# A causal mask inside the score products of a macaron transformer block on eight cores

## The edit

The mask leaves `scores` as a product of its own and leaves the probabilities as a selection. Each group of 32 contraction rows now has 16 for data and 16 spare ones. In the spare rows of the queries stands `block_q` (written once by `fill_q`), in those of the keys stands `block_k` turned (`turn_v`, `place_v`, four copies of 128x1024 on ScalarE), so that the score product itself adds a large negative number where the key comes after the query. The product for keys before the diagonal block needs keys without these rows: `unmask_k` makes `kb_open` on GpSimd, four times. A `mix` unit of 512 columns becomes two products of 256. `clear_q`, `clear_k` and `make_mask` go. The units of a group are taken in the order diagonal, diagonal, open. `PATIENCE`, `AHEAD`, `PREFER` and `LOADED` have new values, so `plan()` gives another order for all of the kernel. The diff, without the lists of weights and the semaphores:

```diff
-COMBOS = [(0, 0, True), (1, 0, False), (1, 1, True)]
+COMBOS = [(0, 0, True), (1, 1, True), (1, 0, False)]
...
-            def make_mask():
...
+            def make_blocks():
...
+            def fill_q(b):
 
                 pool.wait_ge(xn_done, BATCH)
-                g.memset(qs[:, b].bitcast(F32), 0.0).then_inc(q_cleared, 1)
+                groups = qs[:, b].rearrange("p j h i r c -> p (j h i) r c")
+                g.memset(groups[:, :, :, 12:SPARE].bitcast(F32), 0.0)
+                g.tensor_copy(groups[:, :, :, SPARE:GRP], block_q[:].rearrange("p (a r c) -> p a r c", a=1, r=KVH)
+                              .broadcast_to((P, SUB * 2 * REP, KVH, SPARE))).then_inc(q_filled, 1)
...
+            def unmask_k(b, half):
+
+                bank_used(pool, "turn_k", b, half)
+                g.tensor_scalar(kb_open[:, b, half], kb[:, b, half, :, 0:P].bitcast(F32), data_rows[:, 0:1], None,
+                                ALU.mult).then_inc(k_opened, 1)
...
-            def causal(b, u):
-
-                hp, j = divmod(u, PER_HP)
-                bank_used(pool, "mix", b, u)
...
-                g.affine_select(out=v, in_=v, compare_op=ALU.is_ge, fill=0.0, base=0,
-                                pattern=pat, channel_multiplier=-1).then_inc(causal_done, 1)
...
+            def place_v(b, half):
+
+                act.wait_ge(vT_done, 1)
+                tiles = kb[:, b, half].rearrange("p r (t k) -> p (r t) k", t=SUB)
+                ins = s.copy(tiles, ps_of("turn_v")[:, 0:P].rearrange("p (a k) -> p a k", a=1).broadcast_to((P, KVH * SUB, P)))
...
             def scores(b, u):
...
-                pe.wait_ge(mask_made, 2)
                 bank_used(pe, "turn_q", b, u // PER_HP)
                 bank_used(pe, "turn_k", b, half)
+                if not diagonal:
+                    pe.wait_ge(k_opened, 2 * b + half + 1)
                 bank_free(pe, "scores", b, u)
                 o = ps_of("scores", b, u)[:].rearrange("p (r k) -> p r k", r=KVH)
-                if diagonal:
-                    t_.matmul(o, ident_b[:], mask_b[:], start=True, stop=False)
-                t_.matmul(o, q1[:, half, rep, qt * P:(qt + 1) * P], kb[:, b, half, :, kt * P:(kt + 1) * P],
-                          start=not diagonal, stop=True).then_inc(unit_filled, 1)
+                keys = kb[:, b, half, :, kt * P:(kt + 1) * P] if diagonal else kb_open[:, b, half]
+                t_.matmul(o, q1[:, half, rep, qt * P:(qt + 1) * P], keys, start=True, stop=True).then_inc(unit_filled, 1)
...
             def mix(b, u):
...
-                    ins = t_.matmul(o[:], kb[:, b, half, j, 0:P], q2[:, half, i0:i0 + 2, :], start=True, stop=True)
+                    pe.wait_ge(k_opened, 2 * b + half + 1)
+                    both = o[:].rearrange("p (i q) -> p i q", i=2)
+                    t_.matmul(both[:, :, 0:P], kb[:, b, half, j, 0:P], q2[:, half, i0:i0 + 2, 0:P], start=True, stop=True)
+                    ins = t_.matmul(both[:, :, P:2 * P], kb_open[:, b, half, j, :], q2[:, half, i0:i0 + 2, P:2 * P],
+                                    start=True, stop=True)
...
             def values(b, hp):
 
                 n, half = HPS * b + hp, hp // 2
-                pe.wait_ge(causal_done, (n + 1) * PER_HP)
+                bank_used(pe, "mix", b, (hp + 1) * PER_HP - 1)
```

More of the change, by code:

```diff
@@ L49 @@
 RSQRT_MAGIC, NEWTON = 0x5F3759DF, 3
-NEG = -1.0e30
+BLOCK = 2
+BLOCKS = P // BLOCK
+SPARE = GRP // 2
+FAR, NEAR = 2.0 ** 40, 2.0 ** -40
 SMALL = E + 2 * HD + 2 * HEADS
-COMBOS = [(0, 0, True), (1, 0, False), (1, 1, True)]
+COMBOS = [(0, 0, True), (1, 1, True), (1, 0, False)]
 S_UNITS = [(half, rep, c) for half in range(2) for rep in range(REP) for c in range(3)]
@@ L62 @@
 WARM_MATMUL = 0.215
-PATIENCE = 0.08
-AHEAD = (154.6, 54.4, 8.6, 21.3, 53.3, 802.6)
+PATIENCE = 0.02
+AHEAD = (142.21, -103.24, 15.76, -14.03, 866.63, 310.11)
 NO_LEAD = (0,) * 6
 PREFER = {
[L68 to L99, removed]
@@ new lines @@
+    "add_att": (-23.18, -70.7, -10.94, -3.37, 37.97, 177.6), "all_odds": (-103.19, 108.33, -55.46, 57.6, -1.6,
+    -15.92), "balance": (204.41, -64.57, 2.79, 14.72, 13.36, 41.72), "below_one": (-40.22, -1.58, 167.76, 73.17,
+    56.35, 0), "best_two": (101.62, 4.39, 9.42, -58.38, 38.47, 186.01), "choose": (0, 25.38, -29.16, 220.62, 70.78,
+    -73.4), "clear_v": (-0.97, -43.86, 29.21, -11.45, -20.94, 151.91), "collect": (22.53, 449.95, 0, 0, 62.39,
+    -92.37), "combine": (-1.74, -77.17, 7.53, 48.97, -57.37, -197.27), "compare": (9.87, -108.4, -138.25, -75.23,
@@ new lines @@
+    101.46, -5.38), "count": (-147.81, 240.18, 33.28, 21.99, -20.15, 186.11), "denominators": (-11.19, 27.48, 34.24,
+    -88.32, 29.74, -31.46), "down_proj": (-207.39, -27.33, 32.1, 4.77, -1098.8, -46.75), "exp": (-172.52, 5.82,
+    -200.65, 33.37, -15.11, -86.64), "fill_q": (63.05, 32.48, -77.33, -21.26, -5.9, -13), "gate_max": (-61.89,
+    49.47, 77.63, 0, -87.23, 76.19), "gate_proj": (-126.02, 0, -48.79, 59.03, 146.46, 53.44), "gate_tanh": (-107.98,
+    73.36, -2.81, -65.81, -17.16, -46.45), "gated_v": (-8.23, -32.66, 132.05, 79.89, 94.66, 68.11), "guess": (9.27,
@@ new lines @@
+    -19.85, 121.68, 69.07, 78, -221.65), "hidden": (54.99, 251.11, 68.75, 85.93, 140.52, 286.12), "inverse":
+    (-21.28, 13.16, 77.68, 0, 45.07, -112.41), "invert_two": (39.86, 141.46, -28.72, 151.91, 33.19, 173.08),
+    "keep_o": (-115.81, -116.57, -4.74, 50.31, -93.68, 0), "keep_qkv": (217.81, 210.67, 24.85, -36.66, 35.28, 4.43),
+    "less_max": (-1.14, 39.2, -30.89, -118.13, 14.2, -7.25), "load_table": (188.01, 21.87, 0, 43.79, 64.17, 72.13),
+    "logits": (-148.37, -60.77, -25.7, -44.94, 20.68, 46.48), "lower": (28.19, 121.89, -41.58, -37.7, 25.95,
@@ new lines @@
+    -28.45), "make_blocks": (132.76, -20.61, -216.86, -49.27, -29.67, -53.43), "make_gain": (101.72, 92.81, -46.14,
+    0, 61.43, 220.75), "make_ident": (191.54, 25.57, -59.98, 39.92, 0, -309.19), "make_lambda": (-8.5, 77.97,
+    -304.74, 35.85, -97.48, -9.82), "make_ranks": (96.21, -21.35, -82.4, 16.77, -19.76, -12.2), "make_rotary":
+    (61.01, 12.75, -59.64, -87.41, 58.67, -62.01), "mean_sq": (-189.82, 125.09, 37.04, 52.21, 82.31, 20.25), "mix":
+    (-164.06, 100.78, -35.27, 2.49, -84.82, 324.61), "moments": (-57.87, 477.19, -77.38, -59.39, 29.04, 61.88),
@@ new lines @@
+    "newton": (33.63, -41.77, -79.43, -20.61, -119.77, 216.97), "normalise": (-57.13, -76.9, -98.05, 0, -166.22,
+    -42.93), "normed": (-33.9, 122.09, 4.53, -109.46, 0.8, 16), "odds": (-34.41, -116.45, -179.26, 0, 52.29,
+    -29.37), "out_proj": (-32.15, 20.52, 7.55, -38.71, 21.13, -183.5), "place_k": (-32.6, 243.84, -35.9, -108.56,
+    -35.91, -3), "place_q": (-161.74, 200.32, -10.34, 21.06, 22.13, 130.2), "place_q2": (-53.95, 148.08, 9.7, 0,
+    37.9, 84.2), "place_v": (-141.69, 147.4, 21.19, 329.71, -64.61, 202.2), "power": (154.57, 120.62, 13.15, 17.38,
@@ new lines @@
+    10.59, -145.48), "project": (-147.13, -243.89, 7.44, 59.42, 68.79, 7.62), "raise_two": (-62.62, 76.73, -88.33,
+    -83.27, -38.6, -42.7), "rotate": (59.62, 58.75, -43.1, 313.14, -150.25, -120.72), "row_max": (0, 2.36, 92.76,
+    23.09, 17.48, 8.7), "scale_heads": (213.07, 108.56, -15.83, 31.43, 187.67, 48.93), "score_max": (34.94, -69.77,
+    -474.87, 153.73, 52.45, 192.14), "scores": (-98.75, 4.4, -36.04, 0.85, 299.36, 231.96), "shift": (91.25,
+    -191.72, 204.8, 44.23, 43.2, -6.14), "shift_hi": (24.22, 31.21, -110.19, 159.7, -101.84, -9.48), "silu": (0,
@@ new lines @@
+    66.98, 135.89, -9.3, 24.83, 66.22), "silu_mul": (-209.99, -72.72, -19.54, -137.27, -73.94, 182.18),
+    "split_att_hi": (-62, -47.91, 237.54, 7.94, 170.49, 18.62), "split_att_lo": (106.82, 138.93, -84.45, 0.26,
+    10.48, 51.25), "split_first_hi": (0, 5.65, -5.71, -6.05, 54.78, 32.36), "split_first_lo": (-1.57, -38.71,
+    -116.88, 17.56, 56.03, 51.35), "split_gate_hi": (33.1, 62.8, -53.24, -27.31, 0, -133.21), "split_gate_lo":
+    (34.97, 4.97, -29.49, 49.79, 323.04, 0), "split_hi": (-98.2, 29.68, -5, -40.45, -190.36, 129.61), "split_lo":
@@ new lines @@
+    (55.01, 101.89, 0.73, 80.72, 27.41, -29.13), "stack": (-34.92, 119.21, 79.53, 375.81, 261.37, -287.2),
+    "stack_hi": (-71.89, 1.15, -13.62, -299.34, 5.16, 19.24), "stats": (77.26, 245.6, 11.22, -211.56, 25.16, 62.97),
+    "sum_two": (-35.48, -38.04, 4.72, -16, 51.97, -121.25), "times_lambda": (-55.87, -48.06, -106.36, 0, -25.95,
+    -51.36), "turn_k": (-189.07, -20.99, -38, -0.3, -16.09, 267.68), "turn_o": (-139.1, 46.84, 0.72, -22.63, 53.22,
+    17.42), "turn_q": (-219.44, 24.34, -262.52, 3.14, 13.6, 83.52), "turn_q2": (-285.31, 149.78, 2.64, 399.7, 63.9,
@@ new lines @@
+    40.98), "turn_v": (-253.96, 41.84, -14.3, -247.21, 45.63, 44.8), "turn_x": (-119.4, 515.1, -94.52, 0, -403.42,
+    -37.8), "turn_ya": (-124.46, 55.31, 1.46, 234.67, 41.36, 4.11), "unmask_k": (72.34, -179.18, -236.53, -28.28,
+    -4.59, -159.72), "up_proj": (-143.56, 283.76, 207.23, -9.26, 28.71, 442.27), "values": (-67.89, 150.89, 56.04,
```

(99 more changed lines are left out.)

20 lines of the change are left out of this document (removed), and 7 rows, old and new, of the table PARTS.

## The program it belongs to

```python
def causal_attn(q, k, v, scale, mask):
    s = einsum('bhqd,bhkd->bhqk', q, k) * scale
    s = where(mask, s, finfo(s.dtype).min)
    return einsum('bhqk,bhkd->bhqd', softmax(s), v)

def attention(x):                       # S = 256, DIM = 128, 16 heads of 8, 4 key/value heads
    q, k, v = heads(x @ Wq.T), heads(x @ Wk.T), heads(x @ Wv.T) * sigmoid(heads(x @ Wg.T))
    q, k = rotary(rms_norm(q)) * q_gain, rotary(rms_norm(k))
    k, v = repeat(k, 4), repeat(v, 4)   # each head is cut in two halves of 4
    a1 = causal_attn(q[..., :4], k[..., :4], v[..., :4], 0.5, tril)
    a2 = causal_attn(q[..., 4:], k[..., 4:], v[..., 4:], 0.5, tril)
    return merge(concat([a1 - lam * a2, a1 + lam * a2])) @ Wo.T

def ffn(x):                             # 8 experts of 256, the best 2 by softmax(x @ gate_w), and one shared
    return sum(w[e] * ((silu(x @ w_gate[e]) * (x @ w_up[e])) @ w_down[e]) for e in range(8)) + shared(x)

x = x + 0.5 * ffn(layernorm(x))         # x: (16, 256, 128), float32
x = x + attention(layernorm(x))
x = x + 0.5 * ffn(layernorm(x))
```

## The kernel as it stood

| | |
|---|---|
| Executions, us | 164.98, 181.49, 181.16 |
| Span of the profiled execution, its slowest core, us | 163.2 |
| Spans of its eight cores, us | 161.8 to 163.2 |
| PE busy | 154.4 us, 95% |
| DVE busy | 127.3 us, 78% |
| ACT busy | 80.6 us, 49% |
| POOL busy | 48.7 us, 30% |
| Mask products, L1243 | 32, 387 ns each |
| Selections on probabilities, L655 | 48, 485 ns each |

### One profiled run, no edit

How to read it: one execution, slowest core, us unless ns; L and a number is a source line. 1 busy time by engine, 2 the same in 40 slices (tenths; PEclk the granted TensorE clock), 3 DMA queues, 4 the chain that set the end, 5 groups by cost and what they waited for, 6 DMA issues and landing times.

```text
span 163.2 us, 3533 instructions; the slowest of 8 cores (161.8 to 163.2 us)
## 1 busy us (share of the span) xinstructions
PE 154.4 (95%) x1174; PEld 129.2 (79%) x1174; DVE 127.3 (78%) x425; ACT 80.6 (49%) x158; POOL 48.7 (30%) x120
## 2 busy tenths in 40 slices
PE   6968999999999999889999999999999999999993
PEld 4657999998999965456575675677979999999992
DVE  1459899679489999999889779979658999845563
ACT  3345552132522364886998867774933135122210
POOL 3500279342150033864317425651420020000000
PEclk9999999999999999999999999999999999999999
DMA  4999300000000000000000000000000000010001
GB/s 60 202 329 269 126 0 2 0 4 2 0 4 2 2 0 0 4 0 0 0 6 0 0 0 4 0 0 4 0 2 2 4 0 0 4 32 0 4 0 32
DMA packets 2849, 4.49 MB, mean 28 GB/s; under 512 B 400, under 2 KB 1680, under 8 KB 2832
## 3 DMA queue, kind: packets, MB, share of 16 engines
q1 hardware_dynamic: 2832, 4.27, 9.5%
HBM read 4.01 MB, written 0.26 MB: 26 GB/s over the span
## 4 chain that ended last, share of the span: by engine, by line
PE 77%; DVE 10%; DMA 6%; issue 3%; SPq 2%; ACT 0%; DVEq 0%
PE bank L1191 19%; PE bank L1136 11%; PE bank L1138 10%; PE bank L1137 10%; DMA w_raw<-in_experts_dram 6%; PE bank L1270 5%; PE bank L1244 5%; PE bank L1255 4%; DVE mx L1038 4%; PE bank L1243 3%; PE bank L1258 2%; PE bank L1284 2%; PE bank L1219 2%; PE bank L1274 2%; DVE hid L933 2%
## 5 line engine op out<-in xcount | busy, mean ns | idle before, releaser
L1136 PE MATMUL bank<-x_hi,w_hi 128*128 128x256 f32 x144 | 44.5, 309 | 2.8 <-DVE w_lo L797 1.6
L1137 PE MATMUL bank<-x_hi,w_lo 128*128 128x256 f32 x144 | 40.4, 281 | 0.0
L1138 PE MATMUL bank<-x_lo,w_hi 128*128 128x256 f32 x144 | 40.4, 281 | 0.0
L1191 PE MATMUL bank<-w_raw,hid 128*128 128x128 f32 x288 | 38.0, 276 | 0.0
L1191 PEld LDWEIGHTS bank<-w_raw,hid 128*128 128x128 f32 x288 | 35.0, 191 | 0.4 <-DVE hid L933 0.4
L697 ACT ACTIVATE act_g<-bank 128x512 f32<-128x512 f32 x27 | 16.1, 598 | 36.7 <-PE bank L1138 32.0
L1038 DVE TENSOR_REDUCE mx<-bank 128x4 f32<-128x512 f32 x48 | 31.1, 682 | 3.0 <-PE bank L1244 2.9
L1136 PEld LDWEIGHTS bank<-x_hi,w_hi 128*128 128x128 f32 x144 | 27.2, 189 | 6.1 <-DVE hid L933 2.5
L655 POOL TENSOR_SCALAR_AFFINE_SELECT probs<-probs 128x256 f32<-128x256 f32 (+1 forms) x48 | 22.9, 485 | 27.0 <-ACT probs L740 25.7
L933 DVE TENSOR_TENSOR hid<-act_g,bank 128x512 f32<-128x512 f32 x36 | 24.6, 683 | 5.0 <-PE bank L1138 4.9
L740 ACT ACTIVATE probs<-bank 128x512 f32<-128x512 f32 x48 | 26.5, 604 | 1.9 <-PE bank L1258 1.0
(11 more groups left out here) (135 smaller groups left out, 214.6 us busy)
## 6 DMA issues: line engine op xcount, KB each, us to landing
w_raw<-in_experts_dram SPq DMA_DIRECT2D x8, 384.0 KB, 10.6
x_sb<-in_x_dram SPq DMA_DIRECT2D x2, 128.0 KB, 4.7
w_raw<-in_experts_dram SPq DMA_DIRECT2D x1, 256.0 KB, 4.9
wa_raw<-in_att_w_dram SPq DMA_DIRECT2D x1, 176.0 KB, 10.5
w_raw<-in_experts_dram SPq DMA_DIRECT2D x1, 128.0 KB, 3.6
out_dram<-x_sb SPq DMA_DIRECT2D x1, 128.0 KB, 1.8
out_dram<-x_sb SPq DMA_DIRECT2D x2, 64.0 KB, 1.6
small<-in_small_dram SPq DMA_DIRECT2D x1, 28.0 KB, 3.5
```

What stands on the lines that cost most here:

```text
L1136: t_.matmul(o, a_hi, m_hi, start=start, stop=False)
L1137: t_.matmul(o, a_lo, m_hi, start=False, stop=False)
L1138: return t_.matmul(o, a_hi, m_lo, start=False, stop=stop)
L1191: ins = t_.matmul(ps_of("down_proj", c)[:, j * DIM:(j + 1) * DIM], hid[:, c % 3, tokens], w_raw[:, e, 2, h * P:(h + 1) * P], start=h == 0, ...
```

## Measured

Faster: a run takes 3.5% less time than it did.

The change is faster: it stands at 0.9645 of the kernel before, 95% interval 0.9592 to 0.9698. The four executions of after took 160.85, 159.77, 160.29 and 159.91 us, median 160.1 us; the kernel before took 164.98 and 165.49 us. Executions near 181 us, as two in the table of before, are of a slower state, in which those recorded by core show two cores of one die at a granted clock of 0.82 to 0.83, and they are left out of every ratio here. 160.1 over the 165.2 us of the two executions above is 0.969; beside the first experiments the kernel before was executed 23 times more, with a median of 165.9 us, and 160.1 over that is 0.965.

What follows compares the result with a forecast made beforehand. Attention was taken as bound by VectorE first, then by TensorE from 70 us on. Gains of 5.4 less 1.7 plus 0.6, or 4.3 us, plus 0.4 us from reordering, took 164.98 to 160.3 us, range 157.3 to 163.2 us.

Steps and rivals of the forecast that it cites:

- 32 mask products at 0.23 us, 5.4 us on the chain: Attention on TensorE: removing the mask products saves their chain pieces, 8.3% of 65 us, 5.4 us; the rest save nothing.
- Whatever leaves TensorE leaves the time: Attention from 70 us on: TensorE is busy without a gap, so work removed from it shortens the kernel.
- The splits give back 28 times 0.06, 1.7 us: Mix products in attention: a pair of 256 columns takes 0.29 us against 0.23 us undivided, costing 1.7 us.
- The selections are worth 0.6 us: GpSimd in attention: removing 48 selections ends 1.4 us of TensorE weight-load waits, partly filled already, a gain of 0.6 us.
- The new weights, 0.4 us: Whole kernel: the planner's reordering gains 0.4 us from 9 us of TensorE idle time, uncertain by 2 us either way.
- The copies of the spare rows: ScalarE around 20 to 30 us: four place_v copies add about 4 us, costing nothing unless they delay the weight splits.
- The opening of the keys: Start of attention on GpSimd: late open keys, two waits of about 1 us, could help make the kernel slower, 166.5 us.

Runs made afterwards that it cites:

- the first experiments: Follow-up runs on the kernel before, in its own order: without the 32 mask products 0.9916, without the 48 selections 0.997; the unchanged kernel's median beside them was 165.9 us.

## Afterwards

### Why the prediction was near the time and wrong in its terms

The forecast of 160.3 us met 160.1 us, inside its range of 157.3 to 163.2 us. The ratio it implied, 160.3 over 164.98 or 0.972, lies just outside the measured interval of 0.9592 to 0.9698 (0.9645), and its terms were wrong in both directions.

**The main cause.** The gain comes from taking two pieces of work out of attention together, the 32 mask products of TensorE and the 48 selections of GpSimd, in an order made for their absence. Attention is the stretch from the first score product to the last value product, 63.2 us before and 59.8 us after, 3.4 of the 4.4 us by which the mean span of the cores fell. The stretch in us:

| | both in | mask products out | selections out | both out |
|---|---|---|---|---|
| order of before | 63.2 | 61.6 | 62.8 | 60.4 |
| order of after (with the split products and the opened keys; where the selections are in, they were placed by hand) | 65.2 | not run | 62.9 | 59.8 |

Taking both out of the order of before brings 2.8 us of the stretch, and as much of the mean span (162.4 to 159.7 us). The new order, with the rest of the change, brings another 0.6 us of the stretch, and 1.7 us of the mean span in all (159.7 to 158.0 us). Within the new order both are worth 5.4 us of the stretch, since the old work stands 2.0 us worse there than in its own order; but that kernel also has the split products, the opened keys and selections that no plan placed, and its earlier start and shorter end bring it to 0.995 of the kernel before. So the new order is no better for attention with the old work, and the gain needs the removal. The removal in turn needs an order that suits it: the new computation planned with the old weights measured 0.998, with a stretch of about 63 us. Why that third order is so much worse was not found out.

**"32 mask products at 0.23 us, 5.4 us on the chain": the step that failed.** It took the length of a piece in the chain for what its removal saves. With the mask products alone removed, the kernel gained 1.4 us (0.9916) and the stretch 1.6 us. Two things ate the rest. A product's local worth is not its piece: in the new order a score unit mostly takes 0.46 us with it, and without it 0.23 us in some places and 0.27 to 0.34 us in about as many others, where the next product starts later. And a second chain lay just under the first. TensorE's busy time in the stretch fell by 3.5 us, from 61.6 to 58.1 us, but 2.0 us of it turned into waiting, and four selections, 2.6 us, entered the chain of waits that had held none. "Whatever leaves TensorE leaves the time" was read from a window in which TensorE was busy 15.00 of 15 us; in the same stretch VectorE was busy 55.4 of 63.1 us and ScalarE 47.0, so a few microseconds less on TensorE were enough to make it wait for others. In the new order without the selections no such waits came: with the mask products put back the stretch took 62.9 us, without them 59.8 us, and from 70 us on TensorE was busy 48.70 of 48.70 and 45.67 of 45.70 us. There what left TensorE did leave the time, but the 20 products of that part gave 3.0 us, or about 0.15 us each and not 0.23 us.

**"The splits give back 28 times 0.06, 1.7 us": failed.** The two halves of 256 columns start 0.12 us apart and the pair takes 0.24 us, as the whole product does. With the whole product put back in, the attention stretch stayed at 59.8 us and the ratio was 0.9674 against 0.9645, with intervals that overlap. The 0.29 us came from one piece of the chain; the same chain of the kernel before has pairs of 0.24 us and of 0.36 us:

```profile
71.30 0.24 PE bank L1258 x2
85.82 0.36 PE bank L1258 x2
90.23 0.24 PE bank L1258 x2
```

A piece also holds what it waits behind, so 0.29 us was no price of the split. The weight load of each half takes 188 ns, longer than the 0.12 us between the starts, and still costs nothing.

The Trainium skill, in TensorE: Matmul & The Clock Gate, under "Step-by-step: what each phase is for", says that the next tile's weights load while this tile's matmul runs; the trace of the kernel after agrees: in one pair the second half's load starts at 82.76 us, together with the first half's product, and its own product starts at 82.88 us.

**"The selections are worth 0.6 us": right only where they were alone.** The trace showed 1.4 us of waits for them in 4 waits. Taken out alone they gave 0.3% and 0.4 us of the stretch. Once the mask products were gone they were worth 1.2 us in the old order (61.6 to 60.4 us), so there each piece of work hid part of the other; in the new order they were worth 2.3 us even with the mask products in (65.2 to 62.9 us). Two effects of theirs show, and no run tells them apart in time: the value products wait for them, and of VectorE's two steps that write the row maximum into the queries, the one with one tensor input took 235 ns with them and 165 ns without in the new order (185 and 164 ns in the order of before, core 5), the one with two took 201 and 172 ns (223 and 171 ns). The Trainium skill's GPSIMD Engine Reference, "Key points", says that GpSimd shares its SBUF interfaces with VectorE and that they contend when VectorE reads two SBUF inputs or runs in a two-port mode. The two-input step agrees, with 201 against 172 ns and 223 against 171 ns. The step with one tensor input rose as well, and no run here shows its mode.

**"The new weights, 0.4 us": too small, and not a term by itself.** Beside the 0.6 us in the stretch, the first score product came 0.7 us earlier and the part behind the last value product took 41.8 instead of 42.2 us. The three other runs of the new order had the same 41.8 us at the end, whatever they put back, and those of the old order 42.2 us, so these 0.4 us belong to the order. The start does too: those three have their first score product at 55.9 to 56.1 us on average, those of the old order at 57.0 to 57.3 us, and the new computation with the old weights at 57.5 us. What in the order makes the start earlier was not tried alone.

**The copies of the spare rows: right.** The four took 1.01 us each, and ScalarE was busy 10.89 us between 15 and 30 us, where it had been 7.40 us, and the first score product did not come later.

**The opening of the keys: a term that the sum left out.** It was named only as a way to a slower kernel, with two waits of about 1 us. TensorE waited for it once, 0.5 us, but its first run of 1.57 us on GpSimd stands in the chain of the kernel after; what it costs was not measured alone.

So the forecast gain of 4.7 us met a fall of 4.4 us in the spans and of 5.1 us between the medians (165.2 to 160.1 us), and it came that near by luck, by errors that cancelled: the mask products were priced more than three times too high for their removal alone (5.4 against 1.6 us) and still too high for the new order (3.1 us), the split had a price and has none, and the interplay of the two removals and the order was not in the sum.

### What to carry to other kernels

A piece in the chain of waits is not what its removal saves: here 5.4 us of pieces gave 1.6 us, and selections that had no piece in the chain gave 0.4 us. Look for the engine whose work is next in line, and remove both together before judging either. Where the order of the work is planned for given costs, a change of the work is measured with its own plan: the same change measured 0.998 with the old weights and 0.9645 with the new ones. To tell a good plan from a good change, take the work out of the old order and put it back into the new one, as here: out of the old order it gave 2.8 us of the stretch, and back in the new one the stretch was 2.0 us longer than before.

### What was not expected of the hardware

- A float32 product of 512 columns split into two of 256 columns with different weights costs nothing: starts 0.12 us apart, 0.24 us for the pair, beside weight loads of 188 ns.
- A score unit of a bf16 mask product and an fp32r product took 0.45 or 0.46 us to the next start in 25 of 32 cases on core 5, while without the mask product it was 0.23 or 0.24 us in 7 cases and 0.27 to 0.34 us in 8. So 20 mask products cost about 3.0 us where TensorE was always busy, 0.15 us each, and by these distances part of them fell where TensorE would have waited between products anyway.
- With 48 selections running on GpSimd, small VectorE steps of 128x8 elements that write SBUF grew from 165 to 235 ns and from 172 to 201 ns in the new order, and from 164 to 185 ns and from 171 to 223 ns in the order of before; in the new order VectorE's busy time in the page rose from 125.9 to 129.6 us with them.
